# Attention scores on 64-row tiles and stack products on 32-row tiles, with dummy products between them

### Which function is being tuned?

```python
def _L1_attn_ref(hidden_states, Wq, Wk, Wv, Wo, gamma, beta):
    B, T, HID, H, D = 1, 256, 256, 16, 16
    q = (hidden_states @ Wq.T).reshape(b, t, H, D)      # k and v likewise
    q = _feature_map(q, gamma, beta)                    # layer norm of each head; k likewise
    q = q * D ** (-0.5)
    attn = jnp.einsum('bqhd,bkhd->bhqk', q, k) ** 2
    attn = jnp.where(mask, attn, 0.0)                   # causal
    o = jnp.einsum('bhqk,bkhd->bqhd', attn, v)
    z = jnp.sum(attn, axis=-1)
    o = o / (jnp.swapaxes(z, 1, 2)[..., None] + EPS)
    return o.reshape(b, t, H * D) @ Wo.T
x = x + _layernorm(_L0_attn_ref(_layernorm(x), ...))
x = x + _layernorm(_L0_ffn_ref(_layernorm(x), ...))
x = x + _layernorm(_L1_attn_ref(_layernorm(x), ...))
x = x + _layernorm(_L1_ffn_ref(_layernorm(x), ...))
```

### What does the change do?

The scores of a head use only its own 64 rows: the stack of queries has no second slot and no zeros. A unit of scores is a tile of keys for both pairs; it consists of four products of 64 rows, the two heads of a pair on the upper and the lower rows, into two different banks. A group has four units in place of seven, two units have banks at a time in place of three, and ScalarE squares the two banks of a unit in two instructions. In step R a pair's stack reads only the 32 rows of its heads; the two pairs of a group are on different rows and go to different banks, and VectorE makes all copies (the first scores of a group wait for all of them). Three banks in place of four are shared by the other steps; the value products of the group before come in all four units. Dummy products of full rows are added ahead of step R 0 (1), of C 2 (3), of the first unit (6) and of every second unit (1).

```diff
-SCORES = [(0, PRE), (1, PRE), (None, NT - 1)] + [(i, j) for j in range(PRE) for i in range(PAIRS3)]
-P_ORDER = [*range(PRE, NT), *range(PRE)]
-NS = len(SCORES)
+KEYS = [*range(PRE, NT), *range(PRE)]
+NS = len(KEYS)
...
-        qk_bank, score_bank, pv_bank = bank[4:8], bank[4:7], bank[7]
+        qk_bank, score_bank, pv_bank = bank[4:8], (bank[3:5], bank[5:7]), bank[7]
...
-        P_AT, T_AT, O_AT = (2, 3, 4, 5), 1, 5
+        T_AT, O_AT = 1, 2
...
+            yield "C", 2, 0
             yield "R", 0, 1
-            yield "C", 2, 0
-            yield "R", 0, 2
-            yield "R", 0, 3
             yield "D", 2, 0
             for n in range(NG):
                 for i in range(NS):
                     yield "S", n, i
-                    if i < 4 and n + 1 < NG:
+                    if i < 2 and n + 1 < NG:
                         yield "R", n + 1, i
-                    if n and i in P_AT:
-                        yield "P", n - 1, P_AT.index(i)
+                    if n:
+                        yield "P", n - 1, i
...
-        stack_q = c.sb("stack_q", [P, 2, PAIRS3, 2, OWN], F32R)
+        stack_q = c.sb("stack_q", [P, 2, PAIRS3, OWN], F32R)
...
         def claim(pe, *key):
-            if place[key] >= 4:
-                pe.wait_ge(*released[order[place[key] - 4]])
+            if place[key] >= 3:
+                pe.wait_ge(*released[order[place[key] - 3]])
             return shared(*key)
...
+        def wait_squares(eng, m):
+            eng.wait_ge(s_at, 2 * (m + 1))
+
+        def scores_of(n, i, h):
+            size = OWN if KEYS[i] < NT - 1 else P
+            return score_bank[(NS * n + i) % 2][h][:, 0:PAIRS3 * size].rearrange("p (a q) -> p a q", a=PAIRS3)
+
+        def head_rows(h):
+            return slice(h * P // 2, (h + 1) * P // 2)
...
-                    act.activation(out, src, ACT.Square, scale=D3 ** -0.5).then_inc(s_at, 1)
+                    for h in range(2):
+                        act.activation(at_of(n, part, h), scores_of(n, part, h), ACT.Square, scale=D3 ** -0.5)\
+                           .then_inc(s_at, 1)
...
+                    for i in range(PAIRS3):
+                        src = shared("r", n, part, i)
+                        if part:
+                            dve.tensor_copy(stack_k[:, n % 2, i, :], src[:, :]).then_inc(s_stack["k"], 1)
+                        else:
+                            dve.tensor_copy(stack_q[:, n % 2, i, :], src[:, 0:OWN]).then_inc(s_stack["q"], 1)
...
+                    if n == 2:
+                        keep_clock(pe, score_bank[0][0][:, :], prep.hi[:, 0, :], 3)
                     out = claim(pe, "c", n)
...
+                    if n == 0:
+                        keep_clock(pe, score_bank[0][0][:, :], prep.hi[:, 0, :], 1)
...
+                    outs = [claim(pe, "r", n, part, i) for i in range(PAIRS3)]
                     for half_, src in (("hi", c_hi), ("lo", c_lo)):
                         start, stop = half_ == "hi", half_ == "lo"
+                        for i, out in enumerate(outs):
+                            at_pair = (PAIRS3 * n + i) % 4
+                            rows, first = slice(at_pair * 32, at_pair * 32 + 32), 2 * at_pair
+                            if part:
+                                m = pick_k[half_][rows, first:first + 2, :, :].rearrange("p h c d -> p (h c d)")
+                                ins = pe.matmul(out[:, :], m, src[rows, 1 + chunk, :], start=start, stop=stop,
+                                                skip_group_check=True)
...
                 if what == "S":
+                    if (n, part) == (0, 0):
+                        keep_clock(pe, score_bank[0][0][:, :], prep.hi[:, 0, :], 6)
+                    if part == 0:
+                        pe.wait_ge(s_stack["q"], PAIRS3 * (n + 1))
+                        pe.wait_ge(s_stack["k"], PAIRS3 * (n + 1))
+                    j, m = KEYS[part], NS * n + part
+                    if m >= 2:
+                        wait_squares(pe, m - 2)
+                    if m % 2 == 0 and m:
+                        keep_clock(pe, score_bank[0][0][:, :], prep.hi[:, 0, :], 1)
+                    keys, queries = slice(j * P, (j + 1) * P), slice(0 if j < NT - 1 else OWN - P, OWN)
+                    for i in range(PAIRS3):
+                        for h in range(2):
+                            ins = pe.matmul(scores_of(n, part, h)[:, i, :], stack_k[head_rows(h), n % 2, i, keys],
+                                            stack_q[head_rows(h), n % 2, i, queries], start=True, stop=True,
                                             skip_group_check=True)
-                    else:
-                        ins = pe.matmul(out[:, :], stack_k[:, n % 2, pair, keys],
-                                        stack_q[:, n % 2, pair, :, :].rearrange("p h q -> p (h q)"),
-                                        start=True, stop=True)
                     ins.then_inc(s_sc, 1)
```

More of the change, by code:

```diff
@@ L888, in squared_attention @@
                 "C": [(("c", n), s_clo, n + 1)],
-                "R": [(("r", n, part), s_stack["qk"[part >= 2]], (2 * n + part % 2 + 1) * (1 if part >= 2 else 2))],
+                "R": [(("r", n, part, i), s_stack["qk"[part % 2]], PAIRS3 * n + i + 1) for i in range(PAIRS3)],
                 "T": [(("t", n), s_o, n + 1)],
                 "O": [(("o", n), s_olo, n + 1)],
-                "V": [(("w", t), addn.s_sum, t + 1) for t in range(NO)] * (n == 0),
             }.get(what, []):
@@ L898, in shared @@
         def shared(*key):
-            return bank[place[key] % 4]
+            return bank[place[key] % 3]
         def claim(pe, *key):
-            if place[key] >= 4:
-                pe.wait_ge(*released[order[place[key] - 4]])
+            if place[key] >= 3:
+                pe.wait_ge(*released[order[place[key] - 3]])
             return shared(*key)
+        out_bank = score_bank[0]
         def columns(t):
@@ L911, in features, with at_of @@
             return slice(0 if t >= PRE else H3, 2 * H3)
[L913 to L922, removed]
+        def at_of(n, i, h=None):
+            j = KEYS[i]
+            size = OWN if j < NT - 1 else P
+            whole = at[:, n % 2, :, j * 2 * OWN:j * 2 * OWN + 2 * size].rearrange("p a (h q) -> p a h q", h=2)
+            return whole if h is None else whole[:, :, h, :]
+        def wait_squares(eng, m):
[5 more added lines that the diff above has]
+            return slice(h * P // 2, (h + 1) * P // 2)
         @block.sync
@@ L953, in _ @@
                                        pattern=[[-D3, heads], [-1, D3]], channel_multiplier=1).then_inc(s_const, 1)
-            pool.memset(stack_q[:, :, :, :, :].bitcast(F32), 0.0).then_inc(s_const, 1)
             for what, n, part in steps():
[L957 to L961, removed]
-                    else:
-                        diag, mask = whole[:, :, 0:P], tri[:, :].unsqueeze(1).broadcast_to([P, 2, P])
+                if what == "S" and KEYS[part] >= PRE:
+                    wait_squares(pool, NS * n + part)
+                    diag = at_of(n, part)[:, :, :, 0:P]
+                    mask = tri[:, :].unsqueeze(1).unsqueeze(1).broadcast_to([P, PAIRS3, 2, P])
                     pool.tensor_tensor(diag, diag, mask, ALU.mult).then_inc(s_mask, 1)
@@ L1003, in _ @@
                     act.activation(c_hi[:, n, :], shared("c", n)[:, :], ACT.Copy).then_inc(s_chi, 1)
[L1004 to L1013, removed]
                 if what == "S":
@@ L1016, in _ @@
                         act.wait_ge(s_pv, n - 1)
[L1017 to L1022, removed]
-                    act.activation(out, src, ACT.Square, scale=D3 ** -0.5).then_inc(s_at, 1)
+                    act.wait_ge(s_sc, NS * n + part + 1)
+                    for h in range(2):
+                        act.activation(at_of(n, part, h), scores_of(n, part, h), ACT.Square, scale=D3 ** -0.5)\
+                           .then_inc(s_at, 1)
                 if what == "P" and n == NG - 1 and part == NT - 1:
@@ L1072, in _ @@
                     dve.tensor_tensor(c_lo[:, n, :], shared("c", n)[:, :], c_hi[:, n, :], ALU.subtract).then_inc(s_clo, 1)
-                if what == "R" and part >= 2:
-                    dve.wait_ge(s_rf, 4 * n + part + 1)
+                if what == "R":
                     if n >= 2:
                         dve.wait_ge(s_sc, NS * (n - 1))
-                    dve.tensor_copy(stack_k[:, n % 2, part - 2, :], shared("r", n, part)[:, :])\
-                       .then_inc(s_stack["k"], 1)
+                    dve.wait_ge(s_rf, 2 * n + part + 1)
+                    for i in range(PAIRS3):
[4 more added lines that the diff above has]
+                            dve.tensor_copy(stack_q[:, n % 2, i, :], src[:, 0:OWN]).then_inc(s_stack["q"], 1)
                 if what == "P" and part == NT - 1:
@@ L1104, in _ @@
                 if what == "V" and n == 1:
-                    out = [shared("w", t)[:, 0:HID] for t in range(NO)]
```

(32 more changed lines are left out.)

### What does the profiler show before the change?

How to read it: one execution, slowest core, us unless ns; L and a number is a source line. 1 busy time by engine, 2 the same in 40 slices (tenths; PEclk the granted TensorE clock), 3 DMA queues, 4 the chain that set the end, 5 groups by cost and what they waited for, 6 DMA issues and landing times.

```text
span 248.8 us, 4330 instructions; the slowest of 8 cores (247.2 to 248.8 us)
## 1 busy us (share of the span) xinstructions
PE 229.1 (92%) x1532; PEld 188.7 (76%) x1532; DVE 169.2 (68%) x362; ACT 155.7 (63%) x307; POOL 134.6 (54%) x172
## 2 busy tenths in 40 slices
PE   7799999997899999999898999989999699999992
PEld 7788878886576576667586554668999599999991
DVE  3686389778678888877475332482548876775785
ACT  6556877535636887875257988846786176468430
POOL 5125573636508777767850545576655265785502
PEclk9999999999999999999999999999999979999998
DMA  6898200000000000007994000000006333360001
GB/s 140 256 335 281 79 1 3 0 3 0 0 3 0 1 0 0 1 3 207 314 326 169 0 0 3 1 3 0 1 3 253 120 137 111 142 256 0 3 1 42
DMA packets 3333, 19.88 MB, mean 80 GB/s; under 512 B 1008, under 2 KB 1264, under 8 KB 2032
## 3 DMA queue, kind: packets, MB, share of 16 engines
q1 hardware_dynamic: 3312, 19.61, 23.5%
HBM read 19.34 MB, written 0.26 MB: 79 GB/s over the span
## 4 chain that ended last, share of the span: by engine, by line
PE 57%; DVE 17%; ACT 13%; issue 5%; POOL 4%; DMA 3%; SPq 0%; POOLq 0%; ACTq 0%; DVEq 0%
PE ffn_bank L83 8%; PE ffn_bank L85 7%; PE ffn_bank L84 7%; PE attn_bank L83 5%; PE attn_bank L85 4%; PE attn_bank L84 4%; PE attn_bank L1212 3%; PE attn_bank L1194 3%; DMA attn_staged<-w 3%; ACT ffn_h_hi L1420 2%; ACT ffn_relu L1406 2%; PE attn_bank L96 2%; DVE ffn_pair L508 2%; ACT ffn_square L1410 1%; DVE ffn_relu L1497 1%
## 5 line engine op out<-in xcount | busy, mean ns | idle before, releaser
L85 PE MATMUL ffn_bank<-ffn_xT_hi,all_w_lo 128*128 128x256 f32 (+2 forms) x136 | 39.6, 291 | 0.0
L324 POOL TENSOR_TENSOR all_w_lo<-all_w,third_w_hi 128x512 fp32r<-128x512 f32 x16 | 22.5, 1438 | 14.7 <-ACT third_w_hi L320 14.7
L324 POOL TENSOR_TENSOR all_w_lo<-all_w,ffn_w_hi 128x512 fp32r<-128x512 f32 x16 | 22.1, 1410 | 13.2 <-ACT ffn_w_hi L320 13.2
L459 ACT ACTIVATE ffn_h_hi<-ffn_h 128x512 fp32r<-128x512 f32 x15 | 9.5, 632 | 27.2 <-DVE ffn_h L553 27.2
L85 PEld LDWEIGHTS ffn_bank<-ffn_xT_hi,all_w_lo 128*128 128x128 f32 (+1 forms) x136 | 26.1, 192 | 0.6
L1369 POOL TENSOR_TENSOR ffn_h_lo<-ffn_h,ffn_h_hi 128x512 fp32r<-128x512 f32 x14 | 18.1, 1295 | 6.6 <-ACT ffn_h_hi L1420 6.6
L83 PE MATMUL ffn_bank<-ffn_xT_hi,ffn_w_hi 128*128 128x256 f32 x64 | 18.9, 296 | 2.3 <-DVE ffn_h L553 2.3
L964 POOL TENSOR_TENSOR attn_at<-attn_at,attn_tri 128x256 f32<-128x256 f32 (+1 forms) x12 | 10.9, 916 | 17.4 <-ACT attn_at L1023 17.4
L84 PE MATMUL ffn_bank<-ffn_xT_lo,ffn_w_hi 128*128 128x256 f32 x64 | 18.7, 292 | 0.0
L556 DVE TENSOR_TENSOR ffn_h_lo<-ffn_h,ffn_h_hi 128x512 fp32r<-128x512 f32 x15 | 11.2, 745 | 10.5 <-ACT ffn_h_hi L459 10.5
L83 PE MATMUL ffn_bank<-ffn_xT_hi,third_w_hi 128*128 128x256 f32 x64 | 18.0, 281 | 0.0
(11 more groups left out here) (387 smaller groups left out, 763.6 us busy)
## 6 DMA issues: line engine op xcount, KB each, us to landing
all_w<-w SPq DMA_DIRECT2D x8, 1536.0 KB, 8.4
all_w<-w SPq DMA_DIRECT2D x1, 3216.0 KB, 19.4
attn_staged<-w SPq DMA_DIRECT2D x3, 512.0 KB, 8.6
all_w<-w SPq DMA_DIRECT2D x1, 1024.0 KB, 21.0
all_x<-x SPq DMA_DIRECT2D x2, 256.0 KB, 3.3
attn_staged<-w SPq DMA_DIRECT2D x1, 280.0 KB, 6.8
out<-all_x SPq DMA_DIRECT2D x2, 128.0 KB, 1.8
all_carry<-carry SPq DMA_DIRECT2D x1, 0.5 KB, 10.5
```

What stands on the lines that cost most here:

```text
L85: return pe.matmul(out, w_lo, x_hi, start=False, stop=stop, skip_group_check=True)
L324: return eng.tensor_tensor(self.lo[:, at, cols], self.staged[:, at, cols], self.hi[e % len(self.hi)][:, cols], ALU.subtract)
```

### How fast was the old version?

| | |
|---|---|
| median of 3 runs | 249.84 us (249.75 to 250.23) |
| profiled execution | 250.52 us, span 248.8 us on the slowest core |
| spans of the eight cores | 247.2 to 248.8 us |
| TensorE busy | 229.1 us, 92% of the span |
| VectorE busy | 169.2 us, 68% |
| ScalarE busy | 155.7 us, 63% |
| GpSimd busy | 134.6 us, 54% |
| chain of work that ended last | PE 57%, DVE 17%, ACT 13%, issue 5%, POOL 4%, DMA 3% |

### What did the forecast say?

TensorE was taken as the bound, at a granted clock of 1.00. First score +0.6, group 0 -1.5, groups 1 and 2 -2, last group +0.3 sum to -2.6 us: 249.84 - 2.6 = 247.2 us, range 245.0 to 250.4 us.

### Did it help?

Slower: a run takes 5.4% more time than it did.

The changed kernel takes 263.61 us (median of 4 runs, 262.55 to 264.71) against 249.80 us before: a ratio of 1.0544, 95% interval 1.0506 to 1.0582. It is slower by 13.8 us, and the predicted 247.2 us, with a range that ended at 250.4 us, is missed by far.

A forecast was written before the change was run, and what follows sets the result against it.

The forecast's parts named there:

- the rival: Attention groups: half-row products not side by side, or a lower clock for a third of 23.5 us; +8 us, about 255; slower 0.21.
- The step that the forecast leaned on: Attention groups: TensorE sets the pace, busy 23.5 of 24.3 us, at a granted clock of 1.00.
- The expected gain of 2.6 us: Whole attention stage: the sum of all terms, -2.6 us, carried unchanged to the kernel's end.
- first score: Stage start: the first score unit waits for both key copies, 0.70 us each, and starts about 0.6 us later.
- first score to value products of group 0: Group 0: bound by ScalarE, without value products; loses about 1.5 us without the query stack copies.
- group 1: Group with stack products: about 1 us shorter, from fewer score products and halved stack products less two dummies.
- group 2: Group with stack products: about 1 us shorter, making 2 us over groups 1 and 2.
- group 3, to the last value products: Last group: gains some 0.3 us, loses about 0.6 us to the copy-out of the pooled result.
- The saving on the scores: Each group: seven score products become four units, saving about 3 x 0.25 us.
- A dummy: Each group: two added dummies of 512 columns, costing 0.25 us each.
- The stack products: Each group with them: halved, two of 0.47 us for keys and about half that for queries, saving about 0.7 us.
- The wait for the copy of a pooled result: Last group: the pooled result is copied out before the next product can go on, about 0.6 us lost.

### Why was the prediction wrong?

**The main cause: TensorE's clock was lost at the end of the first head group.** The prediction held that the change shortens the stage at the granted clock of 1.00 that the kernel before shows, and named a lost clock only as the rival. The rival came true. On seven of the eight cores of the profiled run the clock fell to 1.2 GHz between 139.5 and 143 us of the span and stayed there for some 10 to 34 us; the value products (squared scores times values) of one tile of keys took 1.01 us on the slowest core where they take 0.57 us at full clock. With five dummies (products whose result nobody reads) of full rows in the time that TensorE idled in group 0, and nothing else altered, the kernel took 250.45 us in place of 263.61 us: the clock is 13.2 us of the 13.8 us lost. The rival's price, 8 us added, was too low as well, since the clock stayed low for longer than the assumed third of the stage on the slowest core, and the slowest of eight cores sets the time.

**Why it was lost.** The change speeds up the scores of the first group, group 0, and makes them wait for ScalarE's squares in units (one tile of keys each) of two banks, so that TensorE idles 1.03 us at the end of the group; and around that gap most of its work is on 64-row and 32-row tiles. The gap by itself doesn't lose the clock. With the same gap but the stack products (which lay queries and keys out for the scores) on all rows again, TensorE was hardly busier (1.99 of 3.00 us against 1.97) and the clock stayed on all cores (252.26 us). With scores on all rows it stayed too (253.23 us), though TensorE idled for 0.85, 0.47 and 0.79 us in group 0 and just ahead of it. And idle time isn't needed: with the gap filled by dummies on 32 rows, so that TensorE was busy in 3.00 of 3.00 us, 11 of 24 spans still show the loss (granted clock 0.81 in that stretch on the slowest core) and the kernel took 259.78 us; with dummies on all rows in the same places none of 80 does. In these runs the products on all 128 rows around the end of group 0 decided, and not the time that TensorE was busy. Whether it is the rows or the tiling of the array that comes with fewer rows stays open. The Trainium skill, TensorE: Matmul & The Clock Gate, section "What's actually happening", puts the clock down to how busy the engine has been recently. Here busy time alone doesn't order the cases: 3.00 of 3.00 us lost the clock and 1.99 of 3.00 us kept it.

**The step that the forecast leaned on, a granted clock of 1.00 in the stage before, was no evidence for the stage after.** It was measured with products of full rows around the gaps, and the wait for squares in group 0 was 0.52 us there in place of 1.03 us. The change took full-row work out of a stretch with idle time; put back there as stack products, as scores or as dummies, it held the clock. The dummies that the change puts ahead of every second score unit stand behind that wait, where they lengthen the work, and not in it.

**The sum at full clock was wrong too.** Core 4 never lost the clock and took 247.8 us against 247.6 us before; the kernel with the gap filled took 250.45 us against 249.82 us. The expected gain of 2.6 us isn't there. By the chain on core 4, from the kernel before to the changed one:

| part | expected | measured | from the chain's starts (us) |
|---|---|---|---|
| first score | +0.6 | +1.4 | 134.12 to 135.55 |
| first score to value products of group 0 | -1.5 | -0.9 | 6.70 to 5.75 |
| group 1 | -1.0 | -0.4 | 6.10 to 5.69 |
| group 2 | -1.0 | -0.1 | 5.49 to 5.43 |
| group 3, to the last value products | +0.3 | +0.9 | 4.34 to 5.26 |
| sum | -2.6 | +0.9 | |

The saving on the scores came as forecast (three units of 0.43 us and one of 0.37 us in place of seven products, 1.7 us against 2.4 us). Other terms were mis-sized. A dummy was priced at 0.25 us, the time of a full product behind another one; it takes 0.43 us, as it stands between row- and column-tiled products (143.25), and only 0.24 us behind a transpose (149.31). The Trainium skill, TensorEngine Tiling (Array Packing), section "Key Properties", says that changing the tiling mode drains the engine. The trace agrees, with 0.43 us against 0.24 us for one and the same product. The score unit behind takes 0.43 us with a dummy ahead of it or without (143.69, 144.69), so the dummy's whole time is added. The stack products were to be halved: for both pairs they take 0.43 us for the queries and 0.66 us for the keys, against about 0.47 us and 0.93 us, so 0.3 us a group and not 0.7 us. A term put at nothing is the turning of the pooled results by two transposes a group: up to the last value products it takes 1.18 us of the chain (148.94, 153.71 and 157.24) in place of 0.60 us, where one of the three lay in a wait. The wait for the copy of a pooled result ahead of the last value products costs 0.5 us (156.74 to 157.24), near the 0.6 us forecast. The first score came 0.8 us later than forecast mostly because of the four dummies ahead of the key stacks of group 0, which begin at 133.23 us in place of 132.55 us; the six dummies ahead of the first unit end only 0.1 us after the copies that they bridge.

That the added dummies cost more than the gain left is shown: with the gap filled and the dummies in groups 1 to 3 left out, the kernel took 248.44 us, 0.6% less than the kernel before, where with them it took 0.2% more.

The stage is 0.9 us longer on core 4 and the span only 0.2 us: the next wait, for a weight split on VectorE, is shorter there (1.02 us in place of 1.72 us). Group 0 gained 0.9 us and not 1.5 us; its wait for squares grew from 0.52 us to 1.03 us, but what the rotation of two units costs there was not tried by itself.

### What carries over to other kernels?

Before products are put on row tiles, look for idle time of TensorE close to them: the granted clock of the stage before was measured with full-row work, and once lost here it stayed lost for 10 to 34 us though the engine was busy. Put dummies into the wait, in a bank that is free at that time, and not behind it: here five in the wait held the clock, and with them six others cost 2.15 us and were not needed. Price a product by its neighbours: the same 512 columns took 0.24 us behind a product of its own shape and 0.43 us behind another, so a single product put between others of another shape costs more than it does in a row of its own kind.

### What did the runs show that was not expected?

- A fully busy TensorE can lose its clock: 3.00 of 3.00 us busy, granted clock 0.81 in that stretch and 0.50 in the next, with products mostly on 32 and 64 rows (the kernel with 32-row dummies in the gap). It can also fail to win it back: 24 us of fully busy time (141 to 165 us), and most of the 9 us after, at 0.50 on one core of the changed kernel.
- The loss differs from core to core in one run of one program: spans from 247.8 to 263.0 us, with no pattern by die. What sets on which cores it happens stays open.
- The mix that couldn't win the clock back on that core could keep it: with the gap filled by full rows and without any dummies in groups 1 to 3, the granted clock was 1.00 there on all eight cores of the profiled run.
- Rows that add nothing to the result were enough to keep the clock: the rows given back to the stack products meet only zeros of the 0/1 matrices, those given back to the scores the zeros of the other head's slot, and both kernels kept the clock (252.26 us and 253.23 us).
